# A fused state-space, attention and gated-FFN block: low halves of the first convs on GpSimd, copies and weight loads reordered, stored rows in two parts

### What does this kernel compute?

```python
xn = _layernorm(x)
# s: state-space branch
xz = xn @ W_in.T                      # 512 -> 2048
x_ssm, z = jnp.split(xz, 2, axis=-1)
xc = causal_depthwise_conv4(x_ssm, conv_w) + conv_b
x_conv = _silu(xc)
p = x_conv @ W_x.T                    # 1024 -> 33: B, C and dt
dt = softplus(p[..., -1] + mean(dt_bias)); A = -exp(A_log)
h = exp(A * dt) * h + dt * B * x      # over 512 steps; y = h . C
s = ((y + D * x_conv) * _silu(z)) @ out_W.T
# g: attention + FFN branch
attn = causal_attention(rms(xn, ln1), Wq, Wk, Wv, Wo)      # 16 heads of 32
mod = 0.1 * tanh(attn @ A_)
h = rms(xn, ln2)
mlp = silu(h @ Wg.T + mod * (h @ A_) @ B_) * (h @ Wu.T) @ Wd.T
return x + s * _silu(xn + mlp)
```

### What does the change do?

- TensorE's transposes of the first rows move from ahead of the branch into it (`first_rows`, in both branches). The first two projections are done together, all high*high products first, then low weights, then low rows.
- Of the input weights only the first block is asked for at once; the others wait until TensorE has turned the first rows. The small conv and bias loads are issued by ScalarE.
- For b = 0 GpSimd makes the low halves of convs 0 to 6 (`conv_low`), and of the weight blocks 2 and 3 in quarters between them; VectorE makes that of conv 7. The low halves of `XP` go from VectorE to GpSimd, those of the output weights from GpSimd to VectorE.
- ScalarE splits weight blocks 2 and 3 before the convs, opens convs two ahead and not one, and copies the output weights in pieces, half of them after the second gate. `rows` run three blocks behind, not two.
- VectorE normalizes the second sequence's rows after `ML`.
- In the attention the high rows of b = 0 are stored after one relay and the low rows after another; the four early FFN columns do all products with high rows first in `how` 0, and wait for the low rows in `how` 1. One low-rank step comes one place earlier.

```diff
         def ahead_weights(sp):
             for c in range(4):
+                if c == 1:
+                    sp.wait_ge(s_tx, 1)
                 sp.dma_start(W0[c], wi_[:, :, 512 * c:512 * c + 512]).then_inc(s_hw[c], 16)
...
+        def first_rows(pe):
+            pe.wait_ge(c_ld, 32)
+            for k in range(4):
+                normed(pe, 0, k)
+        def conv_low(e, b, d):
+            y, u = XC[:, d, :], d % 2
+            e.wait_ge(s_ch, 8 * b + d + 1)
+            if 8 * b + d >= 2:
+                e.wait_ge(s_ro, 8 * b + d - 1)
+            e.tensor_tensor(CL[u][:, :], y, f32(CH[u][:, :]), ALU.subtract).then_inc(s_cl, 1)
+        def split_lo_part(pool, c, m):
+            cols = slice(512 * c + 128 * m, 512 * c + 128 * m + 128)
+            pool.wait_ge(s_wh[c], 1)
+            pool.tensor_tensor(WL[:, :, cols], W0[c][:, :, 128 * m:128 * m + 128], f32(WH[:, :, cols]),
+                               ALU.subtract).then_inc(s_wl[c], 1)
...
-            for d in range(8):
+            first_rows(pe)
+            pe.wait_ge(c_dve, 17)
...
+            for step, w, x, sem, n in ((0, WH, XH, s_xh, 4), (1, WL, XH, s_wl[0], 1), (2, WH, XL, s_xl, 4)):
+                pe.wait_ge(sem, n)
+                for d in range(2):
+                    for k in range(4):
+                        t = pe.matmul(PS[bank_c(0, d)][:, :], w[:, k, 128 * d:128 * d + 128], x[:, k, :], ...)
+                    if step == 2:
+                        t.then_inc(s_pj, 1)
+            for d in range(2, 8):
                 project_x(0, d)
...
+                    rows(0, d - 3)
             gate(0, 0)
-            rows(0, 6)
-            rows(0, 7)
+            for d in range(5, 8):
+                rows(0, d)
...
+            split_hi(act, 2)
+            split_hi(act, 3)
             conv_open(0, 0)
+            conv_open(0, 1)
             for d in range(8):
-                if d < 7:
-                    conv_open(0, d + 1)
                 conv_close(0, d)
-                if d in (1, 3):
-                    split_hi(act, 2 + d // 2)
-                if d in (4, 5):
-                    out_hi(4 * (d - 4))
+                if d + 2 < 8:
+                    conv_open(0, d + 2)
+                if d in (3, 4):
+                    out_hi(2 * d - 2, 2)
...
-                if b == 0:
-                    fast_deviations(dve, 1, 6)
-                    fast_deviations(dve, 1, 7)
                 dve.wait_ge(s_ex, 2 * b + 2)
...
+                if b == 0:
+                    fast_deviations(dve, 1, 6)
+                    fast_deviations(dve, 1, 7)
                 turned_lo(b, 0)
+                if b == 0:
+                    out_lo(0, 3)
                 turned_lo(b, 1)
...
-            for c in range(1, 4):
-                split_lo(pool, c)
-            for i, k in enumerate((0, 4)):
-                pool.wait_ge(s_oh, i + 1)
-                pool.tensor_tensor(OL[:, k:k + 4, :], OS[:, k:k + 4, :], f32(OH[:, k:k + 4, :]), ALU.subtract).then_inc(s_ol, 1)
+            split_lo(pool, 1)
...
+            for d in range(7):
+                conv_low(pool, 0, d)
+                if d < 6:
+                    split_lo_part(pool, 2 + d // 4, d % 4)
...
-                    if a == how == 1:
-                        turned_out(sp, 0)
+                    if a < 2 and how == 1:
+                        turned_out(sp, 0, (a,))
...
-                        pe.wait_ge(m_r[0], 32)
+                    pe.wait_ge(*((a_wk, 64) if how else (m_r[0], 16)))
```

More of the change, by code:

```diff
@@ L111, in first_vector @@
                 lowered(dve, 0, k)
-            fast_rms(dve, 0)
         def first_pool(pool):
@@ L119, in first_tensor @@
             pe.matmul(PS[0][0:1, 0:1], NE[:, 0:1], NE[:, 1:2], start=True, stop=True, skip_group_check=True).then_inc(c_pe, 1)
-            pe.wait_ge(c_ld, 32)
-            for k in range(4):
-                normed(pe, 0, k)
         s_w, s_ho = sems("s_w s_ho")
@@ L194, in fetched_ahead @@
             e.wait_ge(s_ka, 1)
+            e.wait_ge(s_whi, 3)
             e.wait_ge(s_tx, 4)
@@ L350, in gen_vector @@
         def gen_vector(dve):
+            fast_rms(dve, 0)
             fetched_ahead(dve)
@@ L361, in gen_vector @@
                 _, hi, lo, m = gen_chunk(n)
-                dve.wait_ge(s_whi, n + 1)
+                dve.wait_ge(s_whi, n + 4)
                 dve.tensor_tensor(lo, gSTG[n % 2][:, 0:m], f32(hi), ALU.subtract).then_inc(s_wlo, 1)
@@ L539, in ahead_weights @@
             for c in range(4):
+                if c == 1:
+                    sp.wait_ge(s_tx, 1)
                 sp.dma_start(W0[c], wi_[:, :, 512 * c:512 * c + 512]).then_inc(s_hw[c], 16)
                 if c == 0:
-                    sp.dma_start(CW[:, :, :], convw.rearrange("(k p) j -> p k j", p=128)).then_inc(s_w, 16)
-                    sp.dma_start(CB[:, :], convb).then_inc(s_w, 16)
-                if c == 1:
                     sp.dma_start(X0, wx_).then_inc(s_w, 16)
-            sp.dma_start(DB[:, :], dtb).then_inc(s_w, 16)
-            sp.dma_start(DC[:, :], Dp).then_inc(s_w, 16)
             for k in range(8):
@@ L668, in split_lo @@
             e.tensor_tensor(WL[:, :, cols], W0[c], f32(WH[:, :, cols]), ALU.subtract).then_inc(s_wl[c], 1)
+        def conv_low(e, b, d):
[9 more added lines that the diff above has]
+                               ALU.subtract).then_inc(s_wl[c], 1)
         def first_scalar(act):
+            act.dma_start(CW[:, :, :], convw.rearrange("(k p) j -> p k j", p=128)).then_inc(s_w, 16)
+            act.dma_start(CB[:, :], convb).then_inc(s_w, 16)
+            act.dma_start(DB[:, :], dtb).then_inc(s_w, 16)
+            act.dma_start(DC[:, :], Dp).then_inc(s_w, 16)
             act.wait_ge(c_al, 32)
@@ L678, in first_scalar @@
             split_hi(act, 1)
+            act.wait_ge(s_w, 80)
+            for c, to, w in xcols:
+                act.copy(XP[:, :, to:to + w], X0[:, :, c:c + w]).then_inc(s_xw, 1)
         def fast_sync(sp):
@@ L712, in gate @@
             def gate(b, m):
-                if b == 0 and m % 4 == 0:
-                    pe.wait_ge(s_wl[2 + m // 4], 1)
+                if b == 0:
+                    pe.wait_ge(s_wl[2 + m // 4], m % 4 + 1)
                 if m == 0:
@@ L730, in rows @@
                     pe.wait_ge(s_kv, 3)
+                    if b == 0:
+                        pe.wait_ge(s_kc, 1)
+                        pe.wait_ge(s_k, 2)
                     if b:
@@ L849, in off_diagonal @@
                 t.then_inc(s_l2, 1)
-            for d in range(8):
-                project_x(0, d)
[L853 to L858, removed]
+            first_rows(pe)
+            pe.wait_ge(c_dve, 17)
+            pe.transpose(PS[5][:, 0:128], UM[:, 0, :], idn[:, :])
+            pe.transpose(PS[5][0:112, 128:256], CK[:, 0, :, :].rearrange("p j s -> p (j s)"), idn[:, :])
+            pe.transpose(PS[5][0:112, 256:384], CK[:, 1, :, :].rearrange("p j s -> p (j s)"), idn[:, :]).then_inc(s_kt, 1)
+            for step, w, x, sem, n in ((0, WH, XH, s_xh, 4), (1, WL, XH, s_wl[0], 1), (2, WH, XL, s_xl, 4)):
+                pe.wait_ge(sem, n)
+                for d in range(2):
+                    for k in range(4):
+                        t = pe.matmul(PS[bank_c(0, d)][:, :], w[:, k, 128 * d:128 * d + 128], x[:, k, :], start=step == k == 0,
+                                      stop=step == 2 and k == 3, skip_group_check=True)
+                    if step == 2:
+                        t.then_inc(s_pj, 1)
+            for d in range(2, 8):
+                project_x(0, d)
+                if d == 2:
                     pe.wait_ge(s_kv, 2)
-                    pe.matmul(PS[5][:, 384:385], ONE[:, :], MB[:, 0:1], start=True, stop=True, skip_group_check=True).then_inc(s_kp, 1)
-                if d >= 2:
-                    rows(0, d - 2)
+                    pe.matmul(PS[4][:, 384:385], ONE[:, :], MB[:, 0:1], start=True, stop=True, skip_group_check=True).then_inc(s_kp, 1)
+                else:
+                    rows(0, d - 3)
             gate(0, 0)
-            rows(0, 6)
-            rows(0, 7)
+            for d in range(5, 8):
+                rows(0, d)
             for b in range(NB):
@@ L935, in turned_hi @@
                 if 8 * b + d == 0:
-                    act.wait_ge(s_ol, 2)
+                    act.wait_ge(s_ol, 1)
                 if 8 * b + d >= 2:
@@ L946, in mixed_hi @@
                 act.wait_ge(s_y2, 8 * b + d + 1)
+                if 8 * b + d == 0:
+                    act.wait_ge(s_ol, 2)
                 if 8 * b + d >= 2:
@@ L955, in out, with out_hi @@
                 act.copy(ZS[:, 4 + k, :], PS[(2, 3, 6, 7)[k]][:, :]).then_inc(s_oc, 1)
-            def out_hi(k):
+            def out_hi(k, n):
                 act.wait_ge(s_ho, 128)
[L959 to L963, removed]
+                act.copy(OH[:, k:k + n, :], OS[:, k:k + n, :]).then_inc(s_oh, 1)
+            split_hi(act, 2)
+            split_hi(act, 3)
             conv_open(0, 0)
```

(71 more changed lines are left out.)

### What did one profiled run look like?

One profiled execution on the slowest core, in us unless ns is written; L12 is line 12 of the kernel. 1 busy time (PEld: TensorE's weight loads), 2 busy tenths in 40 slices (PEclk: granted clock), 3 DMA queues, 4 the chain that ended last, 5 costly groups with the idle time before them and its releaser, 6 DMA issues.

```text
span 2551.7 us, 38395 instructions
## 1 busy us (share of the span) xinstructions
PE 2475.5 (97%) x14359; PEld 1994.6 (78%) x14359; DVE 1375.5 (54%) x2868; ACT 1060.3 (42%) x1764; POOL 470.3 (18%) x416
## 2 busy tenths in 40 slices
PE   6999999999999899999999899999999999999998
PEld 4778878778788677777777678888888788888887
DVE  7767667667656588888888851222214322222223
ACT  5444544544444477777777731111112211111111
POOL 4000000000001244444442610000000202222222
PEclk9999999999999999999999999999999999999999
DMA  4000000000003676666656411111113312222212
GB/s 142 17 18 17 34 17 17 34 17 17 17 17 104 202 208 202 176 195 184 187 151 191 125 58 50 50 50 50 50 50 124 124 46 96 99 95 99 95 66 83
DMA packets 106971, 228.11 MB, mean 89 GB/s; under 512 B 14976, under 2 KB 15488, under 8 KB 100624
## 3 DMA queue, kind: packets, MB, share of 16 engines
q1 hardware_dynamic: 106528, 225.34, 27.6%
q10 hardware_dynamic: 256, 0.26, 0.0%
HBM read 149.77 MB, written 75.50 MB: 88 GB/s over the span
## 4 chain that ended last, share of the span: by engine, by line
PE 86%; DVE 6%; DMA 3%; issue 2%; ACT 2%; SPq 1%; POOL 0%; DVEq 0%; ACTq 0%
PE PS L72 14%; PE PS L74 13%; PE PS L73 13%; PE PS L2165 4%; PE PS L2167 4%; PE PS L2166 4%; PE PS L1668 3%; PE PS L1687 3%; PE PS L783 2%; PE PS L782 2%; PE PS L784 2%; PE PS L1645 2%; PE PS L1647 2%; PE PS L1646 2%; DMA qk_scratch<-QT 2%
## 5 line engine op out<-in xcount | busy, mean ns | idle before, releaser
L2234 DVE TENSOR_TENSOR SG<-SG,PS 128x512 f32<-128x512 f32 x124 | 85.2, 687 | 644.3 <-PE PS L74 642.5
L74 PE MATMUL PS<-FH,GU 128*128 128x512 f32 x992 | 388.4, 392 | 0.0
L72 PE MATMUL PS<-FH,GU 128*128 128x512 f32 x992 | 387.5, 391 | 0.2 <-DVE DW L2225 0.2
L73 PE MATMUL PS<-FL,GU 128*128 128x512 f32 x992 | 387.6, 391 | 0.0
L1853 DVE CUSTOM_DVE_ANT_0 PS<-PS,MK 128x512 f32<-128x512 f32 (+3 forms) x512 | 243.7, 504 | 90.4 <-PE PS L1668 89.4
L2204 ACT ACTIVATE SG<-PS 128x512 f32<-128x512 f32 x124 | 74.0, 597 | 466.9 <-PE PS L2141 466.9
L2270 POOL TENSOR_SCALAR XN<-XT,MEAN,RSTD 128x512 f32<-128x512 f32 x32 | 68.2, 2131 | 941.9 <-DMA M<-m_scratch 941.9
L1789 ACT ACTIVATE PF<-PS 128x512 f32<-128x512 f32 (+1 forms) x384 | 199.6, 526 | 82.6 <-PE PS L1689 80.0
L2207 ACT CAST GH<-SG 128x512 fp32r<-128x512 f32 x124 | 76.9, 620 | 349.6 <-DVE SG L2234 349.6
L72 PE MATMUL PS<-XH,WH 128*128 128x512 f32 x512 | 213.8, 417 | 5.6 <-issue 5.6
L73 PEld LDWEIGHTS PS<-FL,GU 128*128 128x128 f32 x992 | 186.5, 188 | 41.1
(11 more groups left out here) (294 smaller groups left out, 5311.9 us busy)
## 6 DMA issues: line engine op xcount, KB each, us to landing
qk_scratch<-QT SPq DMA_DIRECT2D x128, 256.0 KB, 4.6
QS<-qk_scratch SPq DMA_DIRECT2D x96, 256.0 KB, 3.9
KS<-qk_scratch SPq DMA_DIRECT2D x96, 256.0 KB, 4.0
FH<-rh_scratch SPq DMA_DIRECT2D x16, 1024.0 KB, 5.6
FL<-rl_scratch SPq DMA_DIRECT2D x16, 1024.0 KB, 7.9
XF<-in_x_dram SPq DMA_DIRECT2D x32, 256.0 KB, 4.0
s_scratch<-ZS SPq DMA_DIRECT2D x8, 1024.0 KB, 4.3
rh_scratch<-RH SPq DMA_DIRECT2D x8, 1024.0 KB, 10.3
```

What stands on the lines that cost most here:

```text
L72: pe.matmul(o, lh(k), xh(k), start=open_ and k == 0, stop=False, skip_group_check=True)
L73: pe.matmul(o, lh(k), xl(k), start=False, stop=False, skip_group_check=True)
L74: last = pe.matmul(o, ll(k), xh(k), start=False, stop=close and k == nk - 1, skip_group_check=True)
```

### How fast was the old version?

| | |
|---|---|
| time, median of 3 | 2556.96 us (2555.15 to 2560.17) |
| profiled execution | 2553.81 us, span 2551.7 us |
| TensorE busy | 2475.5 us (97%) |
| VectorE / ScalarE / GpSimd busy | 1375.5 / 1060.3 / 470.3 us |
| TensorE busy in 10:20, 20:30, 30:40, 40:50, 50:60 us | 3.50, 9.98, 7.68, 8.23, 6.48 us |
| TensorE busy in 60:70, 70:80, 80:90, 90:100 us | 9.62, 7.79, 10.00, 10.00 us |
| granted TensorE clock in 20:30 and 70:80 us | 0.78 and 0.83 (1.00 in the others from 30 on) |
| DMA share in 0:10, 10:20, 20:30, 30:40 us | 0.77, 1.09, 0.92, 0.00 |

### Faster or slower?

The edit hardly moved the run time (-0.33%).

| | before | after |
|---|---|---|
| time, median of 7 | 2555.15 us (2552.75 to 2560.17) | 2548.40 us (2545.83 to 2549.72) |
| ratio to before | | 0.9967, 95% interval 0.9957 to 0.9978 |
| profiled span | 2551.7 us | 2546.4 us |

By the ratio the change makes the kernel faster by 0.33%, which is 8.4 us of 2555 with an interval of 5.6 to 11.0 us. The two medians are 6.8 us apart, and the profiled pair 5.3 us. Each is about half of the 16 us forecast or less, and 2548.40 us lies 1.4 us above the stated range of 2536 to 2547 us.

A forecast was written before the change was run, and what follows sets the result against it. TensorE was taken to bound the kernel, busy for 2475.5 of 2551.7 us. Gains of 5 + 7.3 + 1.8 + 2 + 3 = 19 us, less 3 us of new waits, net 16: 2541 us, 8 times in 10 between 2536 and 2547.

The forecast's parts named there:

- The early start of TensorE: At the start, TensorE begins inside the branch near 15.1 us instead of 20.02, with products of two high halves: 5 us.
- the issue wait: Before the first projection matmul, issue of 1.45 us behind VectorE's low halves; the wait list books 5.6 us.
- The waits for low halves: Projection loop: TensorE's 7.3 us waiting for convs' low halves nearly all gone, with these on GpSimd in short pieces.
- The factors' wait: Wait of 1.8 us gone as the next rows' normalization moves behind it, with perhaps 2 us of following half clock.
- New waits: 3 us against the gain: VectorE, limited by the last convs, does output weights' low half and normalization just ahead of mixing.
- Keys and stored rows: Later in the kernel, waits of 2.0 us for keys and 1.3 us for stored rows mostly go: 3 us.

### Why the forecast had the direction right and twice the size

**The main cause of the outcome.** The change takes 7.7 us out of the first sequence's conv loop: from the first conv's opening to the transposes of its result 35.3 us before, 27.6 after. It opens that first conv 4.6 us later (25.08 against 29.65 us). The projection of the gates behind the loop takes 2.2 us less (30.65 against 28.49). 7.7 - 4.6 + 2.2 is 5.3 us, what the two profiles differ by at the second sequence's transposes and at their ends. The medians of seven runs, 2555.15 and 2548.40 us, are 6.8 us apart, and the ratio gives 8.4 us (5.6 to 11.0), against 16 us forecast. The late opening is shown as a loss. With the convs opened ahead of two weight copies, and all weights asked for at once, the first conv opened at 24.09 us and the kernel took 2540.56 us (ratio 0.9942, 14.8 us of 2555), against 2548.40 us with the change as it is. So the forecast's 2541 us was the time of a kernel that opens its first conv 5.6 us sooner than this one.

**The early start of TensorE, forecast as 5 us: this step failed.** The first product began at 17.19 us, earlier than the 20.02 before but 2.1 us behind the forecast's 15.1, as the last high copy now ended at 17.1. It ran at full clock, which the forecast had not counted on, so the second projection still ended 5.2 us earlier. But this was not worth its 5 us. With the start alone added to the kernel before, the second projection ended 4.9 us earlier and the first conv opened only 1.3 us earlier (23.75 against 25.08), and the kernel took 2555.89 us (ratio 1.0001, interval 0.9992 to 1.0011). With the start put back in the changed kernel it took 2547.28 us against 2548.40, and its second sequence began 3.0 us earlier; there the later weights were asked for 1.4 us earlier too. No run has the old start together with the early openings and early weights, so what the early start is worth there is open. An engine that begins sooner and then waits for the same conv gains nothing. The forecast took the wait ahead of the first product and the waits for the low halves behind it as two terms that add; the second absorbs the first. With the old start in the changed kernel it is the issue wait that stays, 5.2 us, and the waits for low halves are 1.2 us.

**What the early start cost.** The standstill moved into the loop as one wait of 6.1 us, and the clock fell behind it: 0.66 granted in 30 to 40 us, products of 0.43 us and not 0.23 (the level of 1.2 GHz against 2.4) until 39.7 us. With the start as before in the changed kernel there was no wait of that kind, and the clock was 1.00 from 30 us on. The transposes inside the branch also began at 13.24 us, though the first rows were ready near 11.2, and the weights that wait for them were asked for at 14.35. The DMA engines had almost nothing to do in between.

**The waits for low halves, forecast as 7.3 us gone: half right.** They are still 7.0 us, 6.1 of them at the first block, where the late opening counts and not the pace: with the openings ahead of the copies this wait was 2.8 us. Past the first block the pace is as forecast: GpSimd takes 1.3 us per low half, and 0.9 us of waits is left at the end, at VectorE. Moving the low halves has a part in it: with those of seven convs back on VectorE, all else as changed, the kernel took 2551.93 us, 3.5 us more by the medians, though the intervals of the ratios overlap a little, and its second sequence began 3.1 us later.

But most of the loop's gain is not theirs. With them back on VectorE the loop took 29.3 us, so 6.0 of the 7.7 us stayed. The other parts of the change keep these: GpSimd's shorter pieces, openings two ahead, `rows` three blocks behind, and work moved off VectorE and ScalarE. No run separates them. The shorter pieces are the likeliest. In the kernel before four of the eight low halves took 1.55, 1.31, 2.68 and 2.87 us beside GpSimd's subtractions of 4.6 us and more, where one takes 0.68 alone: about 5.7 us lost, by this estimate. Beside pieces of 1.3 us three took 0.83, 1.78 and 1.05 us, 1.6 us lost, and each ended 0.55 us after GpSimd's piece did. The Trainium skill (SBUF — State Buffer, section "SBUF: two separate sides") calls the port pair that the two engines share an exclusive lock, also for a VectorE operation with two inputs in SBUF beside a GpSimd operation that reads SBUF; the trace agrees.

**What was not foreseen.** The forecast put no price on ScalarE's new order, with copies of two weight blocks (3.7 us) ahead of the first opening. Moving them behind it brought the opening to 25.97 us and the second sequence 2.7 us forward. Nor did it price the deferral of the weights. Asking for all at once brought the opening to 26.66 and the second sequence 3.1 us forward, and the first block, which the deferral might have sped up, was copied about as early (12.90 against 12.82 us). The two add, to 6.2 us with both. What is left is a stand of ScalarE right behind its branch: 4.2 us in the changed kernel, 3.92 of them with the data landed, and 3.3, 3.8 and 4.4 us in three of its variants, with the weights asked for early or late. The Trainium skill (Runtime: NRT & Kernel Launch, section Instruction fetch mechanics) says that a taken branch to code outside the loaded window must wait for that code. The stand fits this, but no run here took the branch away, so its cause is not shown.

**The factors' wait, forecast as 1.8 us and 2 us of clock: too much.** The gates' stretch is 2.2 us shorter, where 3.8 were counted. The wait of 1.8 us is gone and the clock in 70 to 80 us is 1.00 where it was 0.83, but the wait for another product of the decays (`CK`) grew from 0.4 to 1.3 us. This was read from the two traces and not isolated.

**New waits, forecast as 3 us against the gain: not where they were put.** They were expected ahead of the mixing, from VectorE. TensorE was busy for all of 80 to 90 us, and beside the one of 6.1 us the new waits in the first 100 us were mainly 0.9 us more for `CK`, 0.6 us for a small constant (`MB`), and 1.9 us more for the first rows, which the early start brings.

**Keys and stored rows, forecast as 3 us: not seen.** The wait for keys fell from 2.0 to 0.8 us and that for stored rows from 1.3 us to nothing. But the two profiles are 5.3 us apart both at the second sequence's transposes and at the end. Traces of kernels whose later stages are alike differ behind those transposes by up to 2.5 us either way, so whether this part brings a microsecond stays open.

### What carries over to other kernels?

Two waits of one engine on the same chain don't add: follow each to the engine that releases the later one, and forecast from that engine's timeline, not from the list of waits. When the start-up is reordered, write down for each engine what now stands ahead of the first operation that others wait for, copies of later data above all. Loads that nobody needs yet should fill idle transfer time and not wait for a compute step, unless a trace shows that they delay the first ones. And when one run undoes one part of a change, compare what it gives back with the whole gain: here it was 1.7 of 7.7 us of the loop.

### What did the runs show of the hardware that was not expected?

Right behind the branch ScalarE stood 3.3 to 4.4 us in four profiles, with the weights early and late, and VectorE 4.3 us in the changed kernel. TensorE's granted clock was 1.00 for its first products when it had been turning rows until 0.4 us earlier. After 5.6 us of idle in the kernel before products took 0.43 us until 24.2 us, and after 6.1 us in the changed one until 39.7 us; after a wait of 1.4 us, with early openings and early weights, the clock stayed at 1.00. In the changed kernel VectorE took 2.33 us for a scaling of 128x16 numbers that took 0.17 us before; it ended as GpSimd's weight subtraction of 4.67 us did.
